# A third accumulating transfer of three tiles instead of two, issued one tile later, and one GpSimd addition fewer

### What does this kernel compute?

```python
h = gelu(embedding @ W0 + b0); h = gelu(h @ W1 + b1)
att = softmax(h @ W2 + b2)                         # 64 x 8
agg_w = einsum('bk,koi->boi', att, weight)         # 64 x 32 x 32
agg_b = att @ bias_k
y = einsum('boi,bih->boh', agg_w, x) + agg_b[:, :, None]
# feed-forward on y as bf16, 2048 rows of 512
qg, sg = quant(y * inv_gate); qu, su = quant(y * inv_up)   # row scale = max|.|/127, rounded
gate = (qg @ w_gate.T) * sg * s_wgate
up = (qu @ w_up.T) * su * s_wup
inter = clip(silu(gate) * up, -10, 10)             # bf16, 256 columns
qi, si = quant(inter * inv_inter)
out = x + (qi @ w_down.T) * si * s_wdown
```

### What was edited?

The third accumulating transfer takes tiles 8, 9 and 10, where it took 8 and 9. GpSimd issues it after the loop, behind `smooth_inter(13)`, where it issued it ahead of that. The GpSimd addition of tile 10 is gone, and with it the separate store of tile 10; SyncE's list now has the store of the three-tile group ahead of that of tile 11, and the counts of its waits follow.

```diff
-    GROUPS = [slice(0, GROUP), slice(GROUP, 2 * GROUP), slice(2 * GROUP, T - 6)]
+    GROUPS = [slice(0, GROUP), slice(GROUP, 2 * GROUP), slice(2 * GROUP, T - 5)]
...
             store_group(0)
             store_group(1)
+            store_group(2)
             sp.wait_ge(added, 1)
-            store(LAST - 5)
-            store_group(2)
+            store(LAST - 4)
             sp.wait_ge(added, 2)
-            store(LAST - 4)
-            sp.wait_ge(added, 3)
             store(LAST - 3)
             sp.wait_ge(last_but_one_done, 1)
             store(LAST - 1)
 
             sp.wait_ge(last_res_done, 1)
             sp.dma_start(out_tiles[LAST][:, LAST_HALVES[0]], x_sb[:, LAST, LAST_HALVES[0]]).then_inc(last_stored, 16)
-            sp.wait_ge(added, 4)
+            sp.wait_ge(added, 3)
             store(LAST - 2)
-            sp.wait_ge(out_stored, 16 * (len(GROUPS) + 5))
+            sp.wait_ge(out_stored, 16 * (len(GROUPS) + 4))
...
             for s in range(STEADY, DRAIN):
                 weigh_silu(s - LAG["siluw"])
-                if s == DRAIN - 1:
-                    add_group(2)
                 if has(s, "xs"):
                     weigh_y(s - LAG["xs"])
                 smooth_inter(s - LAG["xi"])
...
-
+            add_group(2)
             weigh_silu(LAST - 1)
-            wait_tile(pool, res_done, LAST - 5)
-            add_x(LAST - 5)
             smooth_inter(LAST - 1)
             weigh_silu(LAST)
```

### What does the profiler show before the change?

The page is one execution under the profiler, slowest core; times in us unless marked ns, Lnnn a source line. Parts: engine busy times, 40 slices in busy tenths (PEclk is TensorE's granted clock), DMA queues, the critical chain, the costliest instruction groups (busy, mean ns, idle before and its releaser), DMA issues.

```text
span 88.5 us, 1622 instructions
## 1 busy us (share of the span) xinstructions
PE 70.4 (80%) x503; PEld 30.9 (35%) x503; DVE 70.4 (80%) x165; ACT 69.6 (79%) x129; POOL 64.3 (73%) x65
## 2 busy tenths in 40 slices
PE   3999899979689898698989989898968687887000
PEld 1342231235434643435343343544335244322000
DVE  2067888375998989999999988999999997989400
ACT  6179842959999999999999999999999788673000
POOL 2000003999999999779889999988999938899700
PEclk9999999999999999999999999999999999999975
DMA  1999999999300000000000099375009899973480
GB/s 29 257 336 342 390 402 402 388 386 385 120 0 0 4 0 0 4 7 0 0 0 0 0 222 192 70 272 202 0 0 237 178 183 261 378 294 139 173 308 7
DMA packets 6810, 14.54 MB, mean 164 GB/s; under 512 B 688, under 2 KB 1200, under 8 KB 6544
## 3 DMA queue, kind: packets, MB, share of 16 engines
q1 hardware_dynamic: 6224, 11.65, 36.5%
q0 software_dynamic: 432, 2.62, 15.0%
q10 hardware_dynamic: 144, 0.13, 0.4%
HBM read 7.59 MB, written 4.19 MB: 133 GB/s over the span
## 4 chain that ended last, share of the span: by engine, by line
POOL 51%; PE 15%; issue 12%; DVE 11%; ACT 3%; POOLq 2%; DVEq 0%; ACTq 0%
POOL xs L389 29%; POOL xi L374 7%; POOL glu L369 6%; PE bank L805 6%; PE bank L847 4%; POOL x_sb L384 3%; POOL res L439 3%; DVE amax L701 3%; POOL xs L398 3%; DVE bank L604 2%; DVE blocks L658 2%; POOLq L82 1%; DVE res L616 1%; DVE inter L609 1%; PE bank L906 1%
## 5 line engine op out<-in xcount | busy, mean ns | idle before, releaser
L389 POOL TENSOR_TENSOR xs<-y,row_sb 128x1024 f32<-128x1024 bf16 x14 | 30.8, 2201 | 0.0
L473 ACT ACTIVATE xs<-xs,rscales 128x512 f32<-128x512 f32 x32 | 21.4, 722 | 1.6 <-DVE rscales L590 1.6
L847 PE MATMUL bank<-x_sb,blocks 32*32 32x512 f32 (+1 forms) x136 | 19.6, 670 | 0.4 <-DVE blocks L658 0.4
L906 PE MATMUL bank<-wgu,qT 128*128 128x256 bf16 x128 | 17.2, 275 | 2.9 <-ACT qT L494 2.3
L701 DVE TENSOR_REDUCE amax<-xs 128x2 f32<-128x1024 f32 x14 | 16.9, 1210 | 0.4 <-POOL xs L389 0.2
L906 PEld LDWEIGHTS bank<-wgu,qT 128*128 128x128 bf16 x128 | 11.1, 96 | 13.2 <-ACT qT L494 9.7
L369 POOL TENSOR_TENSOR glu<-glu,row_sb 128x256 f32<-128x256 f32 x16 | 12.4, 777 | 3.4 <-ACT glu L499 3.4
L863 PE MATMUL bank<-eyes,xs 128*128 128x128 f16 x128 | 12.0, 220 | 3.6 <-ACT xs L473 1.9
L494 ACT ACTIVATE qT<-bank 128x1024 bf16<-128x1024 f16 x14 | 14.2, 1016 | 0.2 <-PE bank L863 0.2
L374 POOL TENSOR_TENSOR xi<-inter,row_sb 128x256 f32<-128x256 bf16 x15 | 10.8, 722 | 1.3 <-DVE inter L609 1.3
L470 ACT ACTIVATE y<-bank,blocks 128x512 bf16<-128x512 f32 x15 | 10.2, 683 | 1.8 <-PE bank L847 1.8
(11 more groups left out here) (72 smaller groups left out, 76.2 us busy)
## 6 DMA issues: line engine op xcount, KB each, us to landing
x_sb<-x SPq DMA_DIRECT2D x16, 256.0 KB, 8.4
x_sb<-res POOLq DMA_DIRECT2D x2, 1024.0 KB, 7.3
out<-x_sb SPq DMA_DIRECT2D x2, 1024.0 KB, 5.2
out<-x_sb SPq DMA_DIRECT2D x5, 256.0 KB, 2.4
wgu<-w_gate_up SPq DMA_DIRECT2D x2, 512.0 KB, 4.9
wd<-w_down SPq DMA_DIRECT2D x1, 512.0 KB, 6.6
row_sb<-rows SPq DMA_DIRECT2D x1, 512.0 KB, 7.1
x_sb<-res POOLq DMA_DIRECT2D x1, 512.0 KB, 4.9
```

What stands on the lines that cost most here:

```text
L389: nc.gpsimd.tensor_tensor(xs[:, c % XS_BUFS], y[:, c % Y_BUFS, :].unsqueeze(1).broadcast_to((P, 2, H)), inv_gu, ALU.mult).then_inc(xs_done, 1)
L473: nc.scalar.activation(xs[:, c % XS_BUFS, half, :], xs[:, c % XS_BUFS, half, :], ACT.Copy, bias=ROUND_MAGIC, scale=gu_scale(rscales, c, ha ...
L847: last = nc.tensor.matmul(mixed[quarter, :], blocks[quarter, 0:C, c], x_sb[quarter, c, cut], start=True, stop=True)
L906: last = nc.tensor.matmul(gu_ps[b][:, half * I:(half + 1) * I], qT[:, b, half * HC + h, :], top_half(wgu[:, n, h])[:, half * I:(half + 1) ...
```

### How long did it take before?

| what | value |
|---|---|
| median of 3 runs | 90.72 us (89.51 to 91.15) |
| time of the profiled execution | 90.33 us |
| its span | 88.5 us |
| TensorE busy | 70.4 us (80%) |
| VectorE busy | 70.4 us (80%) |
| ScalarE busy | 69.6 us (79%) |
| GpSimd busy | 64.3 us (73%) |
| accumulating transfers of 1024 KB, issue to landing | 7.3 us (median of 2) |
| store of the two-tile group, issue to landing | 5.5 us |
| single-tile stores, issue to landing | 2.4 us (median of 5) |
| granted TensorE clock | 0.98 |

### What did the forecast say?

The prediction took GpSimd to bound the kernel's end; nothing for the removed addition, 0 to 0.1 us for the later issue and 0.3 us for the group's remaining stores summed to 0.4 us, so 91.1 us, between 89.9 and 92.4.

### Faster or slower?

The edit cost 2.5% of the run time.

The changed kernel takes 92.66 us (median of 5 runs, 92.09 to 93.97), the kernel before 90.67 us beside it. The medians differ by 2.0 us. The ratio is 1.0248, with a 95% interval from 1.0192 to 1.0303: slower, clear of noise, though not surely by over 2%. The ratio leaves out executions that took over 1.5% more than the fastest of the same kernel, so it is not quite the quotient of the medians.

What follows compares the result with a forecast made beforehand.

Steps and rivals of the forecast that it cites:

- GpSimd bounds the calculation at the end, and the removed addition of tile 10 is worth nothing there: GpSimd's gapless run from 76.31 us: the removed 1.29 us addition lies before its 0.41 us wait, so nothing gained.
- GpSimd's later issue of the sum delays VectorE by 0.1 to 0.2 us, which ScalarE mostly covers: Tiles 14 and 15: the 0.96 us issue behind tile 13's smoothing delays VectorE, costing 0 to 0.1 us at the end.
- Three tiles land 6.1 us after their issue: Third accumulating transfer: between 4.9 us for two tiles and 7.3 for four, so landing at 78.6 to 79.5 us.
- SyncE is out of the way before the next store, and 0.3 us covers the fuller DMA engines: Last stores: SyncE's 768 KB store issued by 81.5 us, before tile 12's at 82.3; 0.3 us charged for full DMA engines.
- The strongest way named to a faster kernel, ScalarE and VectorE freed by the missing addition: Before GpSimd's last run: SiLU of tile 15 up to 0.8 us earlier, giving 89.9 us; over 2% faster given 0.06.

### Why was the prediction wrong?

The forecast was 91.1 us, between 89.9 and 92.4, with no clear change the likeliest; measured were 92.66 us, 2.0 us over the kernel before (90.67). The main cause: the accumulating transfer that sums tiles 8 to 10 ("the sum") landed too late, 2.1 us before GpSimd's last end where the two-tile sum had landed 8.6 us before it. Then 2.1 MB of stores, those of tiles 8 to 15, had to run at 366 GB/s behind the landing, partly because they needed the sum and partly because SyncE's list had them behind the blocked store of the group. With the changed kernel's issue place, store size and store order kept, and only the sum cut from three tiles to one, the landing came 4.4 us before GpSimd's last end and the kernel took 90.22 us beside 90.81 for the kernel before: nothing of the loss was left.

- **GpSimd bounds the calculation at the end, and the removed addition of tile 10 is worth nothing there: right.** The addition of 1.29 us became waiting (1.06 us ahead of the smoothing of tile 14), and from the SiLU weighing of tile 15 to GpSimd's last end it is 7.17 us after the change, 7.16 before.
- **GpSimd's later issue of the sum delays VectorE by 0.1 to 0.2 us, which ScalarE mostly covers: right for the end.** With the 1.7 us by which the two profiles differ taken off, VectorE's product for tile 14 came 0.3 us late, the SiLU of tile 15 not at all.
- **Three tiles land 6.1 us after their issue: wrong, the first step that failed.** The figure was drawn between 4.9 us for two tiles and 7.3 for four, as if only size counted. It was 8.7 us. With the 1024 KB store of tiles 4 to 7 held back until the sum had landed it was 6.8 us, so the estimate was 0.7 us short for the sum by itself, and the other 1.9 us were the wait behind that store. In the kernel before, the sum was issued 2.1 us ahead of the store and ran first; after the change it was issued 0.6 us behind it and ran second. The two-tile sum too went from 4.9 to 6.7 us when only its issue was moved. The prediction also took 75.6 us for the landing of the two-tile sum; that is when SyncE came to its store, behind that of tile 10 at 75.30. It had landed at 74.9. The Trainium skill, DMA: Bandwidth & Descriptors, under "Issuing engines are not separate DMA queues", says that transfers of all engines end up on the same 16 DMA engines and interleave. That they share is what the trace shows; of interleaving it shows little, as 3 us at 355 GB/s, the whole store, came first, then 3.5 us at 218 GB/s, nearly the whole sum.
- **SyncE is out of the way before the next store, and 0.3 us covers the fuller DMA engines: wrong, the second step.** The stores of 2.1 MB were priced as a small remainder, but their bytes had to be added up from the landing: 83.1 + 1.0 to start + 2.1 MB at 366 GB/s (5.7 us) is 89.8 us. Had GpSimd's last end set it, the last stores would have run until 87.8 (85.17 + 2.6, the 2.6 us taken from the kernel before). The difference is the 2.0 us by which the time from GpSimd's last end to the end of the span grew, from 5.0 to 7.0. The prediction had noted both that the DMA engines are full at the end and that the landing moves by 3 us or more, and looked only at whether SyncE's instructions fit.
- **SyncE's order is a part, not the whole cause.** Tile 11's store waited 2.1 us (81.4 to 83.5) behind the blocked store of tiles 8 to 10. With the group's store put behind that of tile 11 the kernel took 91.68 us beside 90.81, a ratio of 1.0166 (1.0057 to 1.0275): by the medians 0.9 of the 2.0 us were left. The sum landed after 8.0 us in that run instead of 8.7, so some of the gain may not be the order's; how the loss splits between the two stays open.
- **Neither the late issue nor the third tile costs it alone.** With two tiles and the late issue the ratio was 1.0055 (1.0003 to 1.0107); with the two tiles summed early and tile 10 summed late in a transfer of its own it was 1.0045 (0.9993 to 1.0098). By the same adding up of bytes these two late landings (79.9 and 80.5 us) had 1.0 and 0.8 us to spare before they would have cost anything; three tiles, issued late and behind the store, had not.
- **The strongest way named to a faster kernel, ScalarE and VectorE freed by the missing addition, did not come.** The SiLU of tile 15 started where it had. The upper end of the range, 92.4 us, was 0.3 us too low because nothing in it stood for stores that wait behind a late landing.

### What carries over to other kernels?

When a transfer that others wait for moves later, work out its landing from its neighbours on the DMA engines as well as from its size, and then add up the bytes that wait for it, at the rate the trace shows, against the calculation's own end. Cutting an engine's work ahead of its wait on another engine can pay nothing: here 1.29 us of GpSimd's work became 1.06 us of waiting and no gain at the end. Grouping the tile that is ready last with tiles that are ready earlier makes all of them wait; here, giving it a transfer of its own took the ratio from 1.0248 to 1.0045.

### What did the hardware show that was not expected?

- An accumulating transfer from SBUF to SBUF keeps the DMA engines full (share 0.99) at 194 GB/s, while stores reach 366 at a share of 1.01. A byte summed costs nearly as much DMA time as two bytes stored.
- The sum's landing follows the bulk of its data by a time that varies: 2.1 us in the changed kernel, 1.6 with the sum run alone, 1.2 with the group's store behind that of tile 11 (data until 79.7, landing at 80.9), about 0.5 in the kernel before (74.4 to 74.9). In the changed kernel the DMA engines carried 16 GB/s at a share of 0.08 from 81.0 to 83.1 us, and SyncE's store went out at 83.10. The Trainium skill, DMA: Bandwidth & Descriptors, "Anatomy of one DMA — SWDGE (gpsimd) path", puts a fixed cost of about 2.0 us on each transfer issued by GpSimd, most of it confirmation of the last write. The sum of three tiles with nothing beside it took more than that, 2.8 us over its 4.0 us of data. What the few late packets in that stretch wait for, and why the time varies, wasn't tried.
- Summing a single tile of 256 KB behind the 1024 KB store still took 6.4 us, hardly less than two tiles in the same place (6.7): there the wait and the fixed parts are nearly all of it.
